# Attention stage: queries, keys and values change places in PSUM from tile to tile, and the query product waits for each half of the turned rows

### What is the reference?

```python
def _L1_attn_ref(x, Wq, bq, Wk, bk, Wv, bv):
    S, B, D = x.shape
    q = (x @ Wq.T + bq).reshape(S, B, HEADS, D_K)
    k = (x @ Wk.T + bk).reshape(S, B, HEADS, D_K)
    v = (x @ Wv.T + bv).reshape(S, B, HEADS, D_K)
    scores = jnp.einsum('ibhd,jbhd->ijbh', q, k) / np.sqrt(D_K).astype(np.float32)
    causal = jnp.tril(jnp.ones((S, S), dtype=bool))[:, :, None, None]
    scores = jnp.where(causal, scores, -jnp.inf)
    attn = softmax_one(scores, axis=1)
    out = jnp.einsum('ijbh,jbhd->ibhd', attn, v)
...
xn = _layernorm(x, axis=-1)
s = _L1_attn_ref(xn, ...)
g = _silu(_L1_ffn_ref(xn, ...))
x = x + s * g
```

### Which lines change?

In odd tiles queries and values go to pX and keys to pY; in even tiles it is as before. The query product of tile t then takes the place that the keys of tile t-1 held, and waits for their copy instead of for that of the values; the key product waits for the copy of the values of t-1. The query product no longer waits for both halves of xnT ahead of its first instruction: its two bias matmuls wait for no half, its first four matmuls for the first half, and its last four for the second. The copies on ScalarE read from the place that holds the product. The semaphore of the values' copies loses its initial count.

```diff
-def qkv_product(pe, v, n, dst, done):
+def qkv_product(pe, v, n, dst, done, tile=None):
 
     nx = v.next
     for m in range(2):
...
     for kk in range(KD):
+        if tile is not None:
+            pe.wait_ge(nx.t_evac, KD * tile + kk + 1)
         for b in range(B):
             last = pe.matmul(dst[:, b, :], nx.xnT[:, kk, b * P:(b + 1) * P], v.wqkv[:, kk, n * D:(n + 1) * D],
...
             @block.scalar
             def _(act):
-                for s in (v_evac,):
-                    act.sem_inc(s, 1)
-
...
-                    take(q, pY, q_done, q_evac, t, scale=DK ** -0.5)
+                    take(q, (pY, pX)[t % 2], q_done, q_evac, t, scale=DK ** -0.5)
...
-                    take(k, pX, k_done, k_evac, t)
+                    take(k, (pX, pY)[t % 2], k_done, k_evac, t)
...
-                    take(vv[u], pY, v_done, v_evac, t)
+                    take(vv[u], (pY, pX)[t % 2], v_done, v_evac, t)
...
                     t = 2 * i + u
+                    one, other = (pY, pX) if t % 2 == 0 else (pX, pY)
                     if t:
-                        pe.wait_ge(v_evac, t + 1)
-                        pe.wait_ge(t_evac, KD * t + KD)
-                        qkv_product(pe, v, 0, pY, q_done)
+                        pe.wait_ge(k_evac, t)
+                        qkv_product(pe, v, 0, one, q_done, t)
                         if left >= 2:
                             layer0_output(pe, v, t + 2)
-                        pe.wait_ge(k_evac, t)
-                    qkv_product(pe, v, 1, pX, k_done)
+                        pe.wait_ge(v_evac, t)
+                    qkv_product(pe, v, 1, other, k_done)
...
                     pe.wait_ge(q_evac, t + 1)
-                    qkv_product(pe, v, 2, pY, v_done)
+                    qkv_product(pe, v, 2, one, v_done)
```

### What did one profiled run look like?

One profiled execution on the slowest core, in us unless ns is written; L12 is line 12 of the kernel. 1 busy time (PEld: TensorE's weight loads), 2 busy tenths in 40 slices (PEclk: granted clock), 3 DMA queues, 4 the chain that ended last, 5 costly groups with the idle time before them and its releaser, 6 DMA issues. The chain is left out here.

```text
span 1337.4 us, 20503 instructions
## 1 busy us (share of the span) xinstructions
PE 1158.8 (87%) x7464; PEld 792.8 (59%) x7464; DVE 1010.5 (76%) x1924; ACT 624.1 (47%) x979; POOL 643.8 (48%) x624
## 2 busy tenths in 40 slices
PE   3799999999999993349999999999999999999910
PEld 3556655567777672225766667676676766667610
DVE  6767787789999999967686767767677676775538
ACT  4855655443444441026364453735536354463532
POOL 5860000158888887034456454554645546453310
PEclk9999999999999997559999999999999999999965
DMA  8180000011111120016446474564645546543259
GB/s 350 42 275 1 1 1 0 3 46 33 34 33 39 42 68 30 0 37 147 81 96 124 68 151 81 96 120 68 151 82 98 118 67 147 78 79 66 32 165 353
DMA packets 140532, 117.08 MB, mean 88 GB/s; under 512 B 81648, under 2 KB 125552, under 8 KB 140304
## 3 DMA queue, kind: packets, MB, share of 16 engines
q1 hardware_dynamic: 107072, 80.23, 19.7%
q0 software_dynamic: 24624, 34.23, 16.5%
q10 hardware_dynamic: 8736, 1.33, 0.5%
HBM read 55.19 MB, written 44.30 MB: 74 GB/s over the span
## 5 line engine op out<-in xcount | busy, mean ns | idle before, releaser
L1843 ACT ACTIVATE e_h_all<-e_pH,e_b1c,e_h_scale 128x512 f32<-128x512 f32 x256 | 199.8, 781 | 324.7 <-issue 244.9
L1915 PE MATMUL e_pY<-e_w_hi,e_h_hi 128*128 128x256 f16 x1024 | 279.3, 273 | 2.9 <-DVE late L1749 2.9
L1916 PE MATMUL e_pY<-e_w_lo,e_h_hi 128*128 128x256 f16 x1024 | 279.1, 273 | 0.0
L1917 PE MATMUL e_pY<-e_w_hi,late 128*128 128x256 f16 x1024 | 279.1, 273 | 0.0
L1625 POOL DMA_INDIRECT expert_sums<-late,e_dcol x128 | 212.7, 1662 | 100.2 <-DVE late L1789 65.7
L1603 POOL DMA_INDIRECT e_xg<-xn_rows,e_icol x124 | 140.1, 1130 | 241.5 <-DVE e_icol L1641 134.1
L1749 DVE TENSOR_TENSOR late<-e_h_all,e_h_hi 128x512 f16<-128x512 f32 x256 | 177.2, 692 | 34.9 <-ACT e_h_hi L1843 28.8
L1889 PE MATMUL e_pH<-e_xT,e_w_hi 128*128 128x512 f16 x512 | 195.4, 382 | 6.4 <-DVE e_w_lo L1693 2.5
L1891 PE MATMUL e_pH<-e_xT,e_w_lo 128*128 128x512 f16 x512 | 195.3, 381 | 0.0
L1890 PE MATMUL e_pH<-e_xT,e_w_hi 128*128 128x512 f16 x512 | 195.2, 381 | 0.0
L1785 DVE SCALAR_TENSOR_TENSOR late<-e_pY,e_y_scale,logit_st 128x512 f32<-128x512 f32 x64 | 48.1, 751 | 120.2 <-PE e_pY L1917 116.4
(11 more groups left out here) (266 smaller groups left out, 2160.4 us busy)
## 6 DMA issues: line engine op xcount, KB each, us to landing
shared<-expert_w SPq DMA_DIRECT2D x16, 1024.0 KB, 6.5
expert_sums<-logit_st SPq DMA_DIRECT2D x10, 1024.0 KB, 11.0
x_st<-x SPq DMA_DIRECT2D x16, 512.0 KB, 8.9
xn_rows<-shared SPq DMA_DIRECT2D x16, 512.0 KB, 3.0
f_ya<-expert_sums SPq DMA_DIRECT2D x16, 512.0 KB, 7.1
out<-x_st SPq DMA_DIRECT2D x8, 1024.0 KB, 8.2
e_xg<-xn_rows,e_icol POOLq DMA_INDIRECT x128, 2.8
expert_sums<-late,e_dcol POOLq DMA_INDIRECT x128, 3.9
```

What stands on the lines that cost most here:

```text
L1843: last = act.activation(dst, pH[h % NPH][:, :], ACT.Relu, bias=b1c[eu][:, h:h + 1], scale=h_scale[eu][:, 0:1])
L1915: pe.matmul(pY[:, q, :], h_hi[:, h, cols], w2_hi[:, h, :], start=(h == 0), stop=False)
L1916: pe.matmul(pY[:, q, :], h_hi[:, h, cols], w2_lo[:, h, :], start=False, stop=False)
L1917: last = pe.matmul(pY[:, q, :], h_lo[:, h, cols], w2_hi[:, h, :], start=False, stop=(h == HT - 1))
```

### What were the times without the change?

| | |
|---|---|
| median of 3 runs | 1339.4 us (1339.05 to 1341.31) |
| the profiled execution | 1339.15 us, span 1337.4 us |
| PE busy over the span | 1158.8 us (87%) |
| VectorE busy | 1010.5 us (76%) |
| ScalarE busy | 624.1 us (47%) |
| GpSimd busy | 643.8 us (48%) |
| mean granted clock | 0.947 |
| attention tiles | about 262 to 523 us of the span |
| 300 to 340 us: PE, VectorE, ScalarE, GpSimd busy | 37.47, 37.83, 17.80, 33.77 us of 40 |
| 460 to 500 us: the same | 36.20, 38.27, 18.60, 32.31 us of 40 |
| granted clock, 300 to 500 us / 512 to 540 us | 1.00 / 0.56 |

### Faster or slower?

Change in run time: -0.15%.

| | before | after |
|---|---|---|
| median | 1339.64 us (20 runs, 1337.94 to 1342.74) | 1338.29 us (20 runs, 1336.18 to 1339.71) |
| ratio of the times | | 0.9985, 95% interval 0.9979 to 0.9992 |
| the profiled execution, span | 1339.15, 1337.4 us | 1339.01, 1337.2 us |

The change makes the kernel faster by 0.15% of its time, 2.0 us by the ratio (1.1 to 2.8 us by its interval); the two medians lie 1.35 us apart. The forecast was 1338.3 us.

A forecast was written before the change was run, and what follows sets the result against it. The prediction took VectorE to bound the attention tiles, so that only the edges reach the end: 0.7 + 0.1 + 0.3 = 1.1 us less, 1338.3 us, range 1336.5 to 1340.2.

The forecast's parts named there:

- 19 us of TensorE's waiting: Attention tiles but the first: the query product's 1.26 us wait goes, 19 us at most, none of it on VectorE's path.
- Waiting less for the values' copy: Attention tiles: brings nothing of its own, as ScalarE copies the values ahead of the turned rows anyway.
- the copy of the queries holds back the table load and the exponential: Tile 1: queries about 1 us earlier shorten VectorE's longest wait, 2.2 us, by 0.5 to 1.0 us, say 0.7.
- The earlier keys: Last tile but one: VectorE starts its products about 0.1 us after it was free, when the keys' copy ends; gain 0.1 us.
- the slower products there: Last tile but one: four products take 8.54 us beside GpSimd against 4.46; another start moves this some tenths either way, counted 0.3.
- The feared loss: Six tiles: a 1.02 us copy ahead of an exponential VectorE waits for costs 3 us, giving 1342.4 us; chance of slower 0.05.

### Why was the prediction right, and which terms were mis-sized?

**The main cause.** The change is worth only 0.15% (1339.64 to 1338.29 us, ratio 0.9985, 0.9979 to 0.9992) because it shortens TensorE's round per tile, from 15.91 to 15.00 us, while VectorE's own round of 15.93 us sets the tile before and after. Of a gain on TensorE's side only two edges of the 16-tile attention stage reach the end. From the stage's start (VectorE's first memset) to VectorE's copy of the row counts the traces show 273.95 us before and 272.43 after, 1.52 us less, in four parts:

- The exponential of tile 1, counted from the stage's start, comes at 18.25 us before and at 17.53 after: 0.72 us.
- In the last tile but one VectorE starts its query-key products at 227.61 us before and at 226.71 after: 0.18 us more than tile 1 had brought. They no longer wait for the copy of the keys: they start 0.34 us after the start of the multiplication ahead of them (492.32 and 492.66 us), where it was 0.57 us (492.90 and 493.47 us).
- Those four products take 8.54 us before and 7.68 after: 0.86 us.
- The subtraction ahead of the last exponential but one takes 0.42 us before and 0.68 after: 0.26 us back.

The sum is 0.72 + 0.18 + 0.86 - 0.26 = 1.50 us. The whole kernel's ratio, 1.1 to 2.8 us, agrees with it. The wait for each half of the turned rows carries it: alone it made the stage 1.72 us shorter, and the swap of places alone 0.03 us.

The mechanism that was forecast is the one that the traces show, and two terms of its sum were too small: 1.1 us were forecast and 1.5 measured over the stage. That 1338.3 us meets the median of 1338.29 so closely is luck. The forecast started from a median of 1339.4 where 20 runs gave 1339.64, and the medians' 1.35 us, the ratio's 2.0 and the stage's 1.5 differ among themselves by far more than a hundredth.

**VectorE binds the tiles, so 19 us of TensorE's waiting bring nothing there and TensorE only gets further ahead until a copy waits for VectorE: right, with a limit that the forecast didn't see.** TensorE ran 0.9 us a tile ahead up to 356 us. Then the copy of the queries waited for VectorE (6.15 us idle), and where the wait ahead of the bias matmuls had been, one came ahead of the turning of the rows, 1.14 us for VectorE. But that keys were ready 3.5 us before VectorE took them was a lead and not room in each tile. With 1.9 us of VectorE's work per tile left out (the query-key products of one of the four diagonals and their sums), the kernel before took 1337.18 us and a tile still 15.91 us, while the changed kernel with the same work left out took 1322.22 us (2 executions) and 15.01 us per tile. TensorE's loop (three products, logits, turning, and the copies of values and turned rows on ScalarE) was thus, before the change, as long as VectorE's within 0.02 us, though neither waited for the other: a lead stays the same from tile to tile when two loops are equally long. The change made TensorE's loop 0.90 us shorter, less than the 1.26 us of the wait that it removed: the four first matmuls still wait for the copy of the first half, so they start 0.63 us after that copy's begin (399.24 and 399.87 us) where it was 1.65 us before (387.77 and 389.42 us), which gives 1.02 us, and the wait for the second half takes 0.1 us back.

**Waiting less for the values' copy brings nothing: right.** With the swap of places alone the stage took 273.92 us against 273.95 and the kernel's ratio was 0.9998 (0.9989 to 1.0006). With the half-wise wait alone the stage took 272.23 us, all of the gain; there the whole kernel's ratio, 0.9996 (0.9987 to 1.0005), doesn't show it. ScalarE copies the values ahead of the turned rows, so their place is free whenever the rows are there.

**In tile 1 the copy of the queries holds back the table load and the exponential, and giving it earlier brings 0.5 to 1.0 us, say 0.7: right.** It was 0.72. With the wait by halves in tile 1 alone it was 0.90, and the whole stage 0.90 us shorter. In the changed kernel the table load started 0.02 us after the queries' copy ended and before VectorE had delivered: at 282.18 us, with VectorE's subtraction ending at 282.41. So it didn't wait for what the exponential waits for, and what the queries' copy gave came to the exponential in full, as the load still ended after VectorE.

**The earlier keys give 0.1 us in the last tile but one, and the slower products there 0.3 us: the two mis-sized terms.** They were 0.18 and 0.86 - 0.26 = 0.60 us. The forecast took the overlap with GpSimd as something that may go some tenths either way; it has an order and a sign. Before, GpSimd's product with the values started at 493.41 us and took 1.94 us, and VectorE's first product, from 493.47 us, 2.96 us. After, VectorE started at 492.66 us, 0.16 us ahead of GpSimd: its first product took 1.22 us, and GpSimd's 2.85. In these two traces whichever started first had its usual time or near it, and the other ran longer by a little less than what was left of the first: VectorE by 1.74 us where 1.88 were left, GpSimd by 0.91 us where 1.06 were left. With the half-wise wait in tiles 2 to 15 alone VectorE was the first and the four took 7.67 us; with it in tile 1 alone GpSimd was the first, by 0.05 us, and they took 8.55 us. The Trainium skill, "SBUF — State Buffer", section "SBUF: two separate sides", has it that of a VectorE operation with two SBUF inputs and a GpSimd operation that reads SBUF the one that starts first holds the shared ports for the whole instruction. The traces agree with that within 0.15 us, by the two delays above.

**The feared loss did not come.** A ScalarE copy that is caught in front of an exponential was the way to 1342.4 us. After the change ScalarE's copy of the keys stands right behind the exponential (exponential from 490.53 us, copy from 490.86), since ScalarE takes its work in that order and waits there, and VectorE waits 0.48 us for the exponential in each steady tile, as before.

**What stays open.** The time of one execution moves by some 3 to 5 us in each kernel that ran often. A part is seen in the dip of TensorE's granted clock in the first expert: it came 8 us later in the profiled execution of the changed kernel, and 1.5 us of TensorE's lead at 611 us were gone at 614.71 us. With the half-wise wait in all tiles and the places unchanged the dip lies late too (0.71 in 608 to 612 us, 0.86 in 612 to 616); with the swap alone it lies at 604 us (0.57), and with the half-wise wait in tile 1 alone or in the other tiles alone mostly at 604 us as well (0.71 and 0.65). These are single traces. Whether the change moves that dip for good, and so costs part of the gain, stays open.

### What carries over to other kernels?

A lead of one engine over another says nothing of how long its own loop is: compare the loops' periods in the trace (here 15.91 us between TensorE's starts and 15.93 between VectorE's), or take work from the engine that seems to bind and see whether the time follows. A wait taken off the shorter loop paid only at the stage's edges here, and it becomes worth more when the other loop is cut (here 0.90 us per tile, 15 us in all). Where two engines slow each other, look at which one starts first: here 0.05 us decided over 0.86 us.

### What did the runs show of the hardware?

- The order of start between VectorE and GpSimd went with the time of VectorE's four products: with GpSimd 0.05 to 0.06 us ahead they took 8.54 and 8.55 us, with VectorE 0.15 to 0.17 us ahead 7.66 to 7.68 us, with the same operations on both.
- The activation table load (1.28 us) ran ahead of the exponential's wait for VectorE; it began when ScalarE was free (282.18 us, data ready at 282.41 us). The exponential started 0.02 us after the load's end (283.48 us).
- A GpSimd operation on 128x4 values took 1.29 us in one trace and 0.20 us in the others, starting at 272.27 us, where VectorE began an addition of 128x1024 at 272.28 us; in the kernel before the two started at 272.18 and 272.19 us, just as close, and it took 0.20 us. What decides it was not looked into.
